# Cross attention: the score rows for the maxima in three two-bank chunks instead of six one-bank chunks

**Profiler page.** One profiled execution on the slowest core, in us unless ns is written; L12 is line 12 of the kernel. 1 busy time (PEld: TensorE's weight loads), 2 busy tenths in 40 slices (PEclk: granted clock), 3 DMA queues, 4 the chain that ended last, 5 costly groups with the idle time before them and its releaser, 6 DMA issues. The chain is left out here.

```text
span 1181.1 us, 21117 instructions
## 1 busy us (share of the span) xinstructions
PE 1066.3 (90%) x6757; PEld 538.2 (46%) x6759; DVE 749.0 (63%) x1944; ACT 532.1 (45%) x721; POOL 549.3 (47%) x762
## 2 busy tenths in 40 slices
PE   3767888999999999999999999899996499999995
PEld 2444444444445444345544444444221266666663
DVE  2868897767769877776977776675402544444442
ACT  0023445655565655655455666456563122222220
POOL 4136656445456655545555555365411134444442
PEclk9788899999999999999999999999998599999998
DMA  7323244223324422333242333451432712222220
GB/s 194 70 50 72 64 94 76 59 59 59 59 50 106 84 59 59 81 71 64 56 78 50 68 63 72 124 132 37 102 139 68 261 55 69 71 68 67 67 67 31
DMA packets 194103, 93.72 MB, mean 79 GB/s; under 512 B 157984, under 2 KB 187040, under 8 KB 193984
## 3 DMA queue, kind: packets, MB, share of 16 engines
q1 hardware_dynamic: 186784, 67.83, 26.2%
q0 software_dynamic: 4992, 15.34, 4.3%
q10 hardware_dynamic: 2240, 9.44, 2.1%
HBM read 41.07 MB, written 13.76 MB: 46 GB/s over the span
## 5 line engine op out<-in xcount | busy, mean ns | idle before, releaser
L964 ACT ACTIVATE E<-ps_u 128x1024 f32<-128x1024 f32 (+1 forms) x384 | 376.0, 988 | 309.9 <-PE ps_u L819 188.8
L833 PE MATMUL ps_o<-E,Va 128*32 128x512 f32 x1152 | 290.8, 604 | 2.3 <-POOL E L634 2.1
L1140 DVE TENSOR_REDUCE mx<-ps_m 128x3 f32<-128x462 f32 x192 | 109.6, 579 | 59.3 <-PE ps_m L751 57.8
L908 PE MATMUL ps_u<-W,E 128*128 x312 | 143.0, 602 | 0.6 <-DVE E L1338 0.6
L708 PE MATMUL ps_m<-b 128*128 128x256 f32 (+1 forms) x384 | 122.6, 443 | 2.5 <-ACT W L953 1.3
L819 PE MATMUL ps_u<-W 97*128 97x512 bf16 x396 | 118.6, 382 | 6.7 <-ACT E L964 4.7
L589 POOL TENSOR_TENSOR h_rs<-safe_h_rs,minus_half 128x20 f32<-128x20 f32 x32 | 117.5, 3673 | 2.7
L634 POOL TENSOR_SCALAR_AFFINE_SELECT E<-E 128x1024 f32<-128x1024 f32 x64 | 71.6, 1121 | 82.4 <-ACT E L964 82.4
L953 ACT ACTIVATE ps_u<-b 128x1024 f32 x39 | 40.0, 1028 | 122.8 <-DVE E L1349 95.7
L708 PEld LDWEIGHTS ps_m<-b 128*128 128x128 f32 x384 | 69.2, 195 | 44.7 <-issue 13.5
L908 PEld LDWEIGHTS ps_u<-W,E 128*128 128x128 f32 x312 | 57.2, 193 | 58.6 <-issue 58.6
(11 more groups left out here) (195 smaller groups left out, 1678.7 us busy)
## 6 DMA issues: line engine op xcount, KB each, us to landing
b<-in_b ACTq DMA_DIRECT2D x8, 640.0 KB, 8.7
W<-in_x SPq DMA_DIRECT2D x32, 128.0 KB, 2.7
b<-in_xT SPq DMA_DIRECT2D x32, 128.0 KB, 2.3
token_rows<-base SPq DMA_DIRECT2D x32, 128.0 KB, 1.7
token_rows<-h SPq DMA_DIRECT2D x32, 128.0 KB, 2.0
W<-in_L_ffn_W ACTq DMA_DIRECT2D x4, 1024.0 KB, 12.5
W<-in_L_ffn_W SPq DMA_DIRECT2D x4, 1024.0 KB, 8.6
W<-in_L_ffn_W SPq DMA_DIRECT2D x8, 512.0 KB, 9.7
```

The costliest lines, as they stand in the source:

```text
L833: mm = pe.matmul(ps_o[32 * g:32 * g + 32, :], Va[b % 2][:, i, g], E[e][:, (g % 2) * 512:(g % 2) * 512 + 512], start=(p == FIRST[n]), stop= ...
L908: mm = pe.matmul(dst, xT[i][:, k * P:(k + 1) * P], w, start=False, stop=(k == 1), skip_group_check=True)
L964: act.activation(E[e][:, 0:width], ps_u[i][:, 0:width], ACT.Exp).then_inc(rd, 1)
L1140: dve.tensor_reduce(out=mx[:, 3 * c:3 * c + n], in_=src, axis=AX.X, op=ALU.max).then_inc(rd, 1)
```

**Starting point.**

- time, median of 3 runs: 1187.57 us (1186.11 to 1190.44)
- the profiled execution: 1182.81 us, span 1181.1 us
- TensorE matmuls busy: 1066.3 us (90%)
- TensorE weight loads busy: 538.2 us (46%)
- VectorE busy: 749.0 us (63%)
- ScalarE busy: 532.1 us (45%)
- GpSimd busy: 549.3 us (47%)
- mean granted TensorE clock: 0.961

**Computes.**

```python
def _softmax(x, axis=-1):
    return jax.nn.softmax(x, axis=axis)
...
    q = _split_heads(query @ Wq.T + bq)
    k = _split_heads(key @ Wk.T + bk)
    v = _split_heads(value @ Wv.T + bv)
    scores = jnp.einsum('bhqd,bhkd->bhqk', q, k) / jnp.sqrt(jnp.float32(HEAD_DIM))
    attn = jax.nn.softmax(scores, axis=-1)
    out = jnp.einsum('bhqk,bhkd->bhqd', attn, v)
    out = out.transpose(0, 2, 1, 3).reshape(B, S, EMBED)
    return out @ Wo.T + bo
...
x = x + _L0_xattn_ref(_layernorm(x, axis=-1), ctx_1024, ctx_1024, ...)
x = x + _L0_ffn_ref(_layernorm(x, axis=-1), ...)
```

**Modification.** The 16 heads' score rows go in three chunks of six, six and four heads, each into a two-bank buffer, half of its heads in each bank (a head's row of 154 words does not cross a bank), instead of six chunks of three heads (the last of one) in one-bank buffers. One maximum instruction reads a whole chunk through an access pattern over both banks. The steps' estimated lengths, buffer class and dependences in `work()` follow, so the planned order is a new one. The step "x2" of the self attention gets one more wait, on "h2" of the tile before.

```diff
@@ -41,6 +41,7 @@
 PAIRS = [(n, i) for n in range(ST) for i in (n, *range(n))]
 FIRST = [next(s for s, p in enumerate(PAIRS) if p[0] == n) for n in range(ST)]
 N_QS = 3
+ROW_HEADS = (3, 3, 2)
 X_EVERY, X_BATCH, KEYS_AT = 5, 40, 21
 
 PE, DVE, ACTE, POOL, SP = "pe", "dve", "act", "pool", "sp"
@@ -75,7 +76,7 @@
         for n in range(2):
             add(DVE, 1800, at + 1 + 2 * n, c("k_parts", n), c("kv_read"), c("kT", 0) if n else None)
             add(PE, (1300, 700)[n], at + 2 + 2 * n, c("kT", n), c("k_parts", n), take=U)
-            add(DVE, (1220, 370)[n], at + 2.5 + 2 * n, c("Kx", n), c("kT", n), x("key", ST * b - ST - 1, 2), x("row", ST * b - ST - 1, 5),
+            add(DVE, (1220, 370)[n], at + 2.5 + 2 * n, c("Kx", n), c("kT", n), x("key", ST * b - ST - 1, 2), x("row", ST * b - ST - 1, 2),
                 free=[c("kT", n)])
 
     def cross(X):
@@ -88,10 +89,10 @@
         add(PE, 900, at + 1, t("q"), old("turn_q", 2), take=M)
         add(DVE, 2650, at + 2, t("split"), t("q"), t("rstd"), old("turn_q"), free=[t("q")])
         add(SP, 60, at + 2.5, t("turn_q"), t("split"), old("key", 2, 2), lag=3900)
-        for c in range(6):
-            add(PE, 260 if c < 5 else 100, at + 4 + c / 3, t("row", c), t("turn_q"), ("Kx", 1, 0, b), take=M)
-            add(DVE, 600 if c < 5 else 800, at + 4.5 + c / 3, t("max", c), t("row", c), old("max", 1, 5), old("shift"), free=[t("row", c)])
-        add(PE, 120, at + 7, t("shift"), t("max", 5), take=M)
+        for c in range(3):
+            add(PE, 520 if c < 2 else 350, at + 4 + c / 1.5, t("row", c), t("turn_q"), ("Kx", 1, 0, b), take=U)
+            add(DVE, 1110 if c < 2 else 1350, at + 4.5 + c / 1.5, t("max", c), t("row", c), old("max", 1, 2), old("shift"), free=[t("row", c)])
+        add(PE, 120, at + 7, t("shift"), t("max", 2), take=M)
         add(DVE, 1150, at + 7.5, t("spread"), t("shift"), free=[t("shift")])
         for n in range(3):
             add(PE, 600 if n < 2 else 450, at + 8 + n / 4, t("key", n), t("spread"), take=U)
@@ -747,8 +748,10 @@
                         await_read("kT", 1, 0, b)
                         pe.wait_ge(s_qx[X % 2], 16 * (X // 2 + 1))
                     dst = take("row", r, k, b)
-                    for h in range(3 * r, min(3 * r + 3, H)):
-                        mm = pe.matmul(dst[:, (h % 3) * C:(h % 3 + 1) * C], q[0:RS, h], Kb[0:RS, h, 0:C], start=True, stop=True, skip_group_check=True)
+                    n = ROW_HEADS[r]
+                    for h in range(2 * n):
+                        at = (h // n) * 512 + (h % n) * C
+                        mm = pe.matmul(dst[:, at:at + C], q[0:RS, 6 * r + h], Kb[0:RS, 6 * r + h, 0:C], start=True, stop=True, skip_group_check=True)
                     mm.then_inc(ev("row_ps"), 1)
                 if what == "shift":
                     dst = take("shift", 0, k, b)
@@ -1133,12 +1136,12 @@
                         dve.wait_ge(s_qx[(X - 1) % 2], 16 * ((X - 1) // 2 + 1))
                     parts(own, q_tok, P, H, qf[:], rest, SCALE, done="q_split", **QP)
                 if what == "max":
-                    n = 3 if c < 5 else 1
+                    n = ROW_HEADS[c]
                     i, rd, _, after = turn("row", c, *at)
-                    dve.wait_ge(ev("row_ps"), X * 6 + c + 1)
-                    src = ps_m[i][:, 0:n * C].rearrange("p (h n) -> p h n", n=C)
-                    dve.tensor_reduce(out=mx[:, 3 * c:3 * c + n], in_=src, axis=AX.X, op=ALU.max).then_inc(rd, 1)
-                    if c == 5:
+                    dve.wait_ge(ev("row_ps"), X * 3 + c + 1)
+                    src = ps_u[i][:].rearrange("p (a n) -> p a n", a=2)[:, :, 0:n * C].rearrange("p a (h n) -> p a h n", n=C)
+                    dve.tensor_reduce(out=mx[:, 6 * c:6 * c + 2 * n].rearrange("p (a h) -> p a h", a=2), in_=src, axis=AX.X, op=ALU.max).then_inc(rd, 1)
+                    if c == 2:
 
                         dve.wait_ge(rd, after)
                         wait(dve, ev("shiftT_ps"), X)
@@ -1225,6 +1228,7 @@
                     dve.wait_ge(ev("yr_const"), Y + 1)
                     wait(dve, ev("base"), Y)
                     wait(dve, ev("x2_ss"), Y)
+                    wait(dve, ev("h2"), Y)
                     tt(x2[:], row(b, k, y0), ps_m[i][:, 0:D], ALU.add).then_inc(ev("x2"), 1)
                     tt(x2r[:], row(b, k, yr_all), ps_m[i][:, D:DR], ALU.add).then_inc(rd, 1)
                 if what == "h2":
```

**After the run.** The kernel now needs 1.4% more time.

The changed kernel took 1204.59 us (median of 4 runs, 1201.87 to 1206.25) against 1186.86 us for the kernel before, run again beside it (4 runs): 1.0141 times the time, 95% interval 1.0112 to 1.0170. It is slower by 17.7 us, clear of the noise. The profiled execution took 1205.21 us, its span is 1203.5 us. That of the kernel before, with 1182.81 us, was some 4 us faster than its median, so the two traces lie 22.4 us apart and not 17.7.

The account below looks back on a forecast made before the run. The prediction took TensorE to bound the attention stage. From 1187.6 us it took 13 us off for freed one-bank buffers and added 6 us for two-bank waits: 1180.6, stated as 1180 us, range 1166 to 1203.

Parts of the forecast that it names:

- TensorE bounds the attention stage: Attention stage, about 100 to 850 us: TensorE busy 147 to 150 of every 150 us from 250 to 700 us.
- VectorE's saving: Score-row maxima on VectorE: a tile goes from 3476 to 3050 ns, 13.6 us over 32 tiles.
- nearly all off the path: Said of the 13.6 us saved on VectorE's maxima: nearly none of it would shorten the kernel directly.
- The gain of 13 us from freeing one-bank buffers: Matmul side's 24 us of waits for maxima, 120 to 850 us: 3.8 us counted fully, about half of loads' 20 us.
- The cost of 6 us for holding two-bank buffers: 96 chunks each occupy one of two two-bank buffers shared with self-attention scores: new waits of 6 us in all.
- The strongest way to the other side: Chunks wait in VectorE's queue behind a rope or split: about 1201 us; slower overall was given 0.30.
- a gain of 6.5 us: In the about 1201 us case, the one-bank buffers' gain of 13 us, halved.
- a cost of 20.4 us: In the about 1201 us case: 6 us of two-bank waits plus 14.4 us, 0.15 us more at each of 96 chunks.

**Why the prediction was wrong.**

The main cause of the measured outcome: the score rows were moved into the two buffers that the self-attention scores live on, together with the order that was planned for this. With the same long chunks in one-bank buffers and in their order the kernel took 1189.4 us, 0.1% over before (interval -0.1% to 0.3%); in two-bank buffers 1204.6 us. That kernel has the longer chunks and the added wait of "x2" on "h2" too, so neither makes the loss by itself. With the six short chunks of before in two-bank buffers it took 1248.7 us. Each of these kernels has an order of its own, so the runs show what buffer class and order cost together, 15.2 us, and not each alone.

In the trace the matmul side's waits for two-bank buffers went from 11.9 to 32.9 us, 19.7 us of them ended by a maximum, while its 6.2 us of waits for maxima at one-bank buffers went to nothing. Where the time went is read best from the second and third batch, from the first rope step of the second to that of the fourth, the same work in each kernel: first the kernel before, then the long chunks in one-bank buffers, then the changed kernel (stretch, its length, then busy us and count of TensorE's matmuls, of its weight loads, of VectorE, ScalarE and GpSimd, the granted clock, DMA share, GB/s).

```profile
264.95:664.36 399.41, 393.54 (x2916) 187.78 (x2912) 305.33 (x830) 232.14 (x320) 222.70 (x288) 1.00 0.34 68
258.64:666.18 407.54, 401.39 (x2916) 187.56 (x2912) 316.04 (x782) 232.56 (x320) 223.12 (x288) 1.00 0.34 67
271.50:685.05 413.55, 401.21 (x2919) 188.92 (x2917) 308.98 (x790) 232.74 (x321) 219.91 (x288) 1.00 0.32 66
```

Of the 14.1 us that the changed kernel loses here, 6 us is idle time of TensorE (5.9 us before, 6.2 us in one-bank buffers, 12.3 us in two-bank buffers). The other 8 us is no idle time: TensorE is busy longer with the same matmuls (2919 records against 2916), of which one takes as long as before (604 ns, 382 ns and 231 ns for values, scores and score rows, against 604, 382 and 230), so they overlap less. The long chunks in one-bank buffers lose these 8 us as well, so the two-bank buffers are not needed for it. An order alone is enough: with nothing changed but the wished place of the score rows and their maxima, one unit earlier, which gives another planned order, the kernel before took 412.5 us for this stretch, 400.8 us of it busy. With the rows one unit earlier the three kernels took 412.5, 412.1 and 415.9 us, with TensorE idle for 11.7, 12.5 and 11.2 us, so the idle time is no mark of the two-bank buffers in every order either. Each of these figures is from a single trace.

Point by point:

- That TensorE bounds the attention stage, and that its work would not change: held. TensorE was busy for 145 to 147 of every 150 us afterwards. But the same matmuls took 8 us more of busy time in the two batches above, which the prediction did not think of.
- VectorE's saving, 13.6 us by fixed and per-element parts: the rows show 12.9 us (924 elements 1116 ns, 616 elements 793 ns). In the Trainium skill, the page "VectorE: DVE Perf Modes", in its section on the perf-mode tier table, says that `tensor_reduce` has its 1x form only; this trace agrees as far as it goes, with one rate for all sizes: from 616 to 924 elements the maximum grew by 323 ns, 1.05 ns an element, and from 154 to 462 by 326 ns. But "nearly all off the path" was too strong. With maxima over 16 of the 154 keys only, some 70 us less of VectorE time and an unchanged order, the kernel before ran 13.9 us faster.
- The gain of 13 us from freeing one-bank buffers, which took 3.8 us of matmul waits fully and half of the weight loads' 20 us: this step failed outright. In one-bank buffers the merged chunks took about 20 us out of those waits and left the time where it was (1189.4 us, 0.1% over before). Whether the waits of weight loads beside busy matmuls, counted as half a loss, are worth nothing, or the new order took back what they gave, is not shown; with the rows wished one unit earlier, the long chunks in one-bank buffers were 24 us faster than the short ones (1188.3 against 1211.9 us).
- The cost of 6 us for holding two-bank buffers: this term was too small. It was 15 us with the order that came with it, the distance to the same chunks in one-bank buffers. The estimate took a hold to be 0.6 us of matmuls and 1.1 us of maximum plus a little queueing, 1.7 us and more. In the trace a chunk held its buffer for 3.7 us on average, 2.2 us of it waiting for VectorE, twice with both buffers full and TensorE standing for 5.7 and 5.9 us. VectorE's idle time ahead of the maxima had fallen from 57.8 to 8.5 us. This, too, depends on the order: with the rows wished one unit earlier, in the same two-bank buffers, the idle time was 44.6 us and the hold 2.7 us. With short maxima and unchanged orders the two kernels were 7.7 us apart instead of 17.7, so some 10 us of the difference, give or take 6, goes with the length of the maxima.
- The strongest way to the other side, a chunk held behind a rope step while the exponentials run on one buffer, at 1201 us: such places stand in the timeline, and the number came within 4 us. That is luck in part. It was made of a gain of 6.5 us, which did not come, and a cost of 20.4 us, which was 15. And with the maxima behind the two longest waits moved ahead on VectorE alone, the kernel still took 1203.2 us: TensorE stood for the next result of VectorE instead.
- What the prediction did not weigh is the order. The list scheduler plans anew when a buffer class changes. Wishing the rows one unit earlier made the kernel before 2.0% slower and left the changed one only 0.5% slower than before. In that order the distance between two-bank and one-bank buffers is 0.35%, with intervals that just touch, against 1.3% in the other. Both point the same way, but only the second is clear of the noise; how the 15 us split between holding a buffer and the order planned for it is not settled.

TensorE's clock can have a part in the rest. Ahead of the two batches above, the mean granted clock was 0.87 in the changed kernel, 0.92 before and 0.93 with the long chunks in one-bank buffers, and the stretch ends at 271.5, 265.0 and 258.6 us. From these means and lengths, the changed kernel spent some 71 us at 1.2 GHz, the lower of the clock's two levels, and the kernel before some 42 us. These 29 us more, at half the speed, could cost 14 us at the most. Both are estimates. So the clock could account for all of the 6.6 us lost there. The stand of 5.7 us lies in that stretch as well, and the two are not separated. In the two batches that follow the clock was 1.00, so the 14.1 us lost there have nothing to do with it.

**What to carry to other kernels.**

Before moving a step to another buffer pool, count who else lives on that pool and who gives the buffer back: here the users were self-attention scores that turn a buffer round in some 1.7 us (0.6 us of matmuls and 1.0 us of exponential), and the new user was given back by VectorE, which does its steps in a fixed order and held a chunk for 3.7 us on average. Look at the idle time ahead of the reader: here VectorE stood 57.8 us for score rows before, and 8.5 us where a hold was far longer than the instruction (3.7 against 1.1 us). The sum of such waits is no price, though: moving maxima ahead took 10 us out of them and nothing off the time. Where a scheduler fixes the order, a change is timed together with an order: compare with a twin that changes the order alone before crediting or blaming the instruction. Here the change costs 17.7 us in one order and, against the kernel before in the same other order, gains 20 us.

**What the runs showed beyond that.**

A shift of one unit in the wished place of the score rows moved the kernel before by 26 us (1186.0 to 1211.9), more than the change itself did. Moving 3 of 96 maxima ahead of the steps behind which TensorE visibly stood for over 5 us left the time as it was. The kernel has no third two-bank buffer: two of two banks, three of one and the self-attention output make eight. The Trainium skill, page "PSUM — Partial Sum Buffer", section "Specifications (TRN2)", gives eight banks of 512 fp32 values a partition; no run here shows that limit.
